# Issuing the fourth pair's store ahead of the load of the fifth four in a conditioned residual kernel

## The chip, the cores and the metric

One core of one Trainium2 chip runs the whole kernel. The metric is the device time of one execution in microseconds (us), as the median of several runs.

## The reference, cut to what matters

There are 128 batches, each an x of 128 channels by 1024 time steps in float32. Two layers follow each other; each adds to x a product of x with a 128x128 matrix that is picked per batch from a table (200 matrices for the first layer, 8 for the second), and the second adds a picked bias too.

```python
def _L0_cond_ref(x, conditions, weights):
    w = weights[conditions]
    return jnp.einsum('bct,bcd->bdt', x, w)

def _L1_cond_ref(x, subjects, weights, bias):
    w = weights[subjects]
    b = bias[subjects]
    out = jnp.einsum('bct,bcd->bdt', x, w)
    out = out + b[:, :, None]
    return out
x = x + _L0_cond_ref(x, itok_B_1_198, L0_cond_weights)
x = x + _L1_cond_ref(x, itok_B_0_7, L1_cond_weights, fside_8xS_0)
```

Every x is read from HBM once (64 MiB in all) and every result is written to HBM once (64 MiB).

## The kernel before, in words

**Tiling.** The 128 batches are 32 fours (a four is 4 batches, 2 MiB of x; `quad` in the code) or 64 pairs (2 batches, 1 MiB). A ring `xy` in SBUF holds 8 pairs, which are 4 fours; one turn of the ring is a round, and there are 4 rounds of 16 batches. Names like (r, q) give the round and the four in it, counted from 0, so the fifth four of the program is (1, 0): it is loaded into the ring's first four slots, where pairs 0 and 1 of round 0 were. The fourth pair of the program is pair 3 of round 0.

**The work on one batch.** TensorE multiplies the two picked matrices into one (`product`, L291), VectorE adds the parts that come from the residual (`sum_m`, L374), and TensorE multiplies x by the result in two halves of 512 columns into PSUM (`results`, L310). VectorE takes the left half back to `xy` and adds the bias (`left`, L382), ScalarE the right half (`right`, L406). The result stands in `xy` where x was, and is stored from there. GpSimd copies the picked matrices and biases for the pairs of later rounds (`pick`, L242 and L244).

**Transfers.** All transfers of x, of the results and of the first layer's matrices (`w_home<-w_t`, 64 KB each) are issued by SyncE (SP) in an order that is written out by hand, on one queue (the last two halves apart). SP works through its program strictly in order: while it waits in front of one transfer, nothing behind it is issued. A load into slots of the ring waits until the stores from these slots have landed (`load_quad_again`, L169, which waits on `stored[q]` and then issues at L148). A store waits until VectorE and ScalarE have written the results (`wait_out`, L153 to L157): `store_pair` (L164, issued at L166) for one pair, `store_quad` (L159, issued at L162) for a four. In front of the matrices' loads for a later pair (`load_w0`, L138, issued at L129), SP reads words that say which matrix is needed and whether the load is to be made (L123).

**The front.** In round 0 the first two fours are stored pair by pair (`BY_PAIR = 2`), all others as fours. The semaphore `stored[0]` counts the stores of pairs 0 and 1, `stored[1]` those of pairs 2 and 3, each 16 when it has landed. So the load of the fifth four, (1, 0), waits for the stores of pairs 0 and 1; the load of the sixth, (1, 1), waits for the stores of pairs 2 and 3. The lines that the change touches are L194 and L195, in the part written out by hand from L187 to L202. Behind it the loop of L203 keeps three fours' transfers on the way.

**What waits on the front's transfers.** TensorE's `results` of pair 0 of round 1 wait for the load of (1, 0), those of pair 2 of round 1 for the load of (1, 1). GpSimd's picks for pairs 2 and 3 of round 1 wait for `stored[1]` (L276).

Of the kernel before, what the change touches and what calls it, by code (L numbers as in the profile page):

```python
# [11 lines left out]
def conditioned_residual_kernel(nc, x, cond, w0_t, w1_bias, out):  # L12
# [11 lines left out]
    NQ, C, QB, T = x.shape  # L24
    B = NQ * QB
    N0, _, D = w0_t.shape
    N1 = w1_bias.shape[1]
    assert C == D == 128
# [15 lines left out]
    with ExitStack() as ctx:  # L44
# [65 lines left out]
        def pair_of(t, n, s):  # L110
            return t[n, :, (s % QUAD) * PAIR:(s % QUAD + 1) * PAIR, :].rearrange("c k t -> c (k t)")

        def stored_once(r, q):

            return r * 16 + (16 if q < BY_PAIR else 0)
# [4 lines left out]
        def _(sp):  # L120
# [17 lines left out]
            def load_w0(r, s, pairs=1):  # L138

                for n in range(s, s + pairs):  # L140
                    sp.wait_ge(w0_loaded[n], r * (PAIR * 16))
                b = r * ROUND_B + s * PAIR
                words = words_of(load_words[0:1, bass.ds(b, pairs * PAIR), :].rearrange("o b f -> o (b f)"))
                for k in range(pairs * PAIR):
                    load_one(b + k, s + k // PAIR, words[2 * k], words[2 * k + 1])

            def load_quad(r, q):
                sp.dma_start(slots(q), quad_of(x, r, q)).then_inc(x_loaded[q], 16)  # L148
# [4 lines left out]
            def wait_out(r, s):  # L153
                for k in range(PAIR):
                    b = s * PAIR + k
                    sp.wait_ge(left_out[b % YB], r * (ROUND_B // YB) + (b // YB + 1))  # L156
                    sp.wait_ge(right_out[b % YB], r * (ROUND_B // YB) + (b // YB + 1))  # L157
# [6 lines left out]
            def store_pair(r, s):  # L164
                wait_out(r, s)
                sp.dma_start(pair_of(out, r * QUADS + s // QUAD, s), xy[:, s, :, :].rearrange("c k t -> c (k t)"))\  # L166
                  .then_inc(stored[s // QUAD], 16)

            def load_quad_again(r, q):  # L169
                sp.wait_ge(stored[q], stored_once(r, q))  # L170
                load_quad(r, q)
# [19 lines left out]
            store_pair(0, 1)  # L191
            load_w0(1, 2)
            store_pair(0, 2)
            load_quad_again(1, 0)  # L194
            store_pair(0, 3)  # L195
            load_w0(1, 3)
            store_quad(0, 2)
            load_quad_again(1, 1)
# [31 lines left out]
        def _(pool):  # L230
            def pick(r, s):


                pool.wait_ge(w0_loaded[s], r * (PAIR * 16) + PAIR * 16)
                _, words = nc.values_load_multi_w_load_instructions(
                    pick_words[0:1, bass.ds(r * ROUND_B + s * PAIR, PAIR), :].rearrange("o b f -> o (b f)"),
                    engines=(mybir.EngineType.Pool,),
                    skip_runtime_bounds_check_because="each word is checked against its own range below")
                for k in range(PAIR):
                    home = nc.s_assert_within(words[2 * k], 0, B - 1)  # L240
                    i = nc.s_assert_within(words[2 * k + 1], 0, N1 - 1)
                    nc.gpsimd.tensor_copy(w0_pick[:, s, k, :],  # L242
                                          w0_home[:, bass.ds(home, 1), :].rearrange("k b c -> k (b c)"))
                    last = nc.gpsimd.tensor_copy(  # L244
                        j_pick[:, s, k, :], j_all[:, bass.ds(i, 1), :].rearrange("c n d -> c (n d)"))
                last.then_inc(picked, 1)

            def pick_first(s):


                _, words = nc.values_load_multi_w_load_instructions(
                    cond_words[0:1, 1, s * PAIR:(s + 1) * PAIR], engines=(mybir.EngineType.Pool,),
                    skip_runtime_bounds_check_because="each word is checked against its own range below")
                for k in range(PAIR):
                    i = nc.s_assert_within(words[k], 0, N1 - 1)
                    last = nc.gpsimd.tensor_copy(  # L256
                        j_pick[:, s, k, :], j_all[:, bass.ds(i, 1), :].rearrange("c n d -> c (n d)"))
                last.then_inc(picked, 1)
# [191 lines left out]
```

## Time and profile before

| | us |
|---|---|
| median of 3 runs | 343.29 (343.15 to 343.69) |
| the profiled execution's own time | 343.02 |
| its span in the trace | 341.2 |
| TensorE matmul busy | 265.8 (78% of the span) |
| VectorE busy | 126.2 (37%) |
| ScalarE busy | 96.9 (28%) |
| GpSimd busy | 65.3 (19%) |

The transfers move 140.80 MB at a mean of 413 GB/s. The profiled execution is one run, 0.27 us under the median of the timed ones; 1.8 us of its time lie outside the span (343.02 less 341.2). "DMA share" in a view of windows is the time that the packets begun in that window took, as a share of 16 DMA engines; it can stand a little above 1, as a packet is counted where it begins. "GB/s" is the bytes of these packets over the window. So a window with a share near 1 and a low GB/s holds packets that were slow, not engines that had nothing to do. The landing of a transfer is the moment when its semaphore has its full count.

### The profile page before, as it was taken

The numbers are of one execution on the slowest core, as the hardware profiler recorded it, in microseconds if no ns is written. First come the engines' busy times: TensorE is split into PE (matmuls) and PEld (weight loads), VectorE is DVE, ScalarE is ACT, GpSimd is POOL, SyncE is SP. The second block draws the span as 40 slices with busy tenths as digits, with TensorE's granted clock in tenths as the row PEclk, the third lists the DMA queues.
The fourth block names the chain that finished last, engine by engine and source line by source line (L and its number), as shares of the span: only waits on it lengthen the run. The fifth ranks groups of instructions, "written<-read, shape, count | busy, mean of one in ns | idle before, by whom it ended". The sixth has DMA issues, their size and how long they took to land.

```text
span 341.2 us, 4867 instructions
## 1 busy us (share of the span) xinstructions
PE 265.8 (78%) x774; PEld 128.7 (38%) x774; DVE 126.2 (37%) x202; ACT 96.9 (28%) x135; POOL 65.3 (19%) x249
## 2 busy tenths in 40 slices
PE   1799996888979798776887777887677987777980
PEld 1444453434434344333343333443333443333430
DVE  3155452342424334333433333433333433333440
ACT  1133341231413324222332224322233322223330
POOL 2400221132122211222111222111222111222000
PEclk9999998997979989999999999999999999999995
DMA  7999999999999999999999999999999999999993
GB/s 308 418 409 396 359 425 421 417 419 434 426 426 424 424 422 431 423 421 424 425 416 434 424 430 430 423 427 429 421 426 434 425 434 412 440 417 424 424 424 155
DMA packets 24058, 140.80 MB, mean 413 GB/s; under 512 B 2673, under 2 KB 14322, under 8 KB 15474
## 3 DMA queue, kind: packets, MB, share of 16 engines
q1 hardware_dynamic: 23760, 140.20, 99.1%
q10 hardware_dynamic: 290, 0.53, 0.4%
q14 instruction: 7, 0.06, 0.0%
q8 instruction: 1, 0.02, 0.0%
HBM read 76.03 MB, written 67.11 MB: 419 GB/s over the span
## 4 chain that ended last, share of the span: by engine, by line
DMA 60%; SPq 17%; PE 13%; issue 7%; ACT 0%; DVE 0%; DVEq 0%
DMA out<-xy 54%; PE y_ps L310 11%; SPq L129 9%; SPq L123 5%; DMA xy<-x 4%; DMA w_home<-w_t 2%; PE m_ps L291 2%; SPq L148 2%; ACT xy L406 0%; SPq L162 0%; SPq L151 0%; SPq L203 0%; SPq L156 0%; PE home_ps L324 0%; SPq L176 0%
## 5 line engine op out<-in xcount | busy, mean ns | idle before, releaser
L310 PE MATMUL y_ps<-xy,m_sb 128*128 128x512 f32 x512 | 244.8, 613 | 56.5 <-DMA xy<-x 55.4
L310 PEld LDWEIGHTS y_ps<-xy,m_sb 128*128 128x128 f32 x512 | 92.5, 195 | 159.9 <-issue 159.9
L406 ACT ACTIVATE xy<-y_ps,j_pick 128x512 f32<-128x512 f32 x128 | 87.9, 687 | 227.3 <-PE y_ps L310 227.3
L382 DVE TENSOR_SCALAR xy<-y_ps,j_pick 128x512 f32<-128x512 f32 x128 | 96.1, 750 | 151.3 <-PE y_ps L310 151.3
L242 POOL COPY w_pick<-w_home 128x128 f32 x112 | 32.8, 293 | 239.2 <-issue 239.2
L291 PEld LDWEIGHTS m_ps<-j_pick,w_pick 128*128 128x128 f32 x224 | 34.7, 196 | 28.6 <-issue 28.6
L374 DVE TENSOR_TENSOR m_sb<-m_ps,j_pick 128x256 f32<-128x256 f32 x64 | 27.1, 424 | 44.6 <-PE m_ps L291 44.6
L291 PE MATMUL m_ps<-j_pick,w_pick 128*128 128x128 f32 x224 | 34.5, 277 | 0.0
L244 POOL COPY j_pick<-j_all 128x129 f32 x112 | 33.0, 295 | 0.1
L406 ACT ACT_TABLE_LOAD x7 | 9.0, 1283 | 7.6 <-POOL j_pick L256 7.5
L291 PE MATMUL m_ps<-j_pick,w_home 128*128 128x128 f32 x32 | 5.7, 308 | 6.5 <-DMA w_home<-w_t 6.5
L291 PEld LDWEIGHTS m_ps<-j_pick,w_home 128*128 128x128 f32 x32 | 5.6, 223 | 10.4 <-issue 10.4
L256 POOL COPY j_pick<-j_all 128x129 f32 x16 | 4.7, 295 | 10.1 <-issue 9.6
L316 PE MATMUL cond_ps<-cond_row,ones 1*128 1x128 f32 x2 | 0.8, 480 | 2.4 <-DVE cond_row L345 2.4
L365 DVE TENSOR_TENSOR load_words<-home_ps,batch_less_b 1x128 int32<-1x128 f32 x1 | 0.3, 279 | 4.7 <-PE home_ps L324 4.7
L348 DVE TENSOR_TENSOR j_all<-j_all,eye 128x1024 f32<-128x1024 f32 x1 | 1.2, 1224 | 2.0 <-DMA j_all<-w_bias 2.0
L316 PEld LDWEIGHTS cond_ps<-cond_row,ones 1*128 1x128 f32 x2 | 0.5, 304 | 2.4 <-issue 2.4
L345 DVE CAST cond_row<-cond_words 1x128 f32<-1x128 int32 x1 | 0.2, 215 | 2.1 <-DMA cond_words<-cond 2.1
L324 PE MATMUL home_ps<-eye,home_less_b 128*1 128x128 f32 x2 | 0.6, 394 | 0.0
L317 PEld LDWEIGHTS cond_ps<-ones,cond_row 1*128 1x128 f32 x2 | 0.5, 328 | 0.0
L317 PE MATMUL cond_ps<-ones,cond_row 1*128 1x1 f32 x2 | 0.4, 277 | 0.0
L355 DVE TENSOR_SCALAR same<-cond_ps,cond_col 128x128 f32<-128x128 f32 x1 | 0.4, 351 | 0.0
(16 smaller groups left out, 2.8 us busy)
## 6 DMA issues: line engine op xcount, KB each, us to landing
xy<-x SPq DMA_DIRECT2D x30, 2048.0 KB, 15.0
out<-xy SPq DMA_DIRECT2D x29, 2048.0 KB, 14.9
w_home<-w_t SPq DMA_DIRECT2D x128, 64.0 KB
out<-xy SPq DMA_DIRECT2D x5, 1024.0 KB, 10.5
xy<-x SPq DMA_DIRECT2D x3, 1024.0 KB, 7.6
xy<-x SPq DMA_DIRECT2D x4, 256.0 KB, 13.3
j_all<-w_bias SPq DMA_DIRECT2D x1, 516.0 KB, 3.5
out<-xy SPq DMA_DIRECT2D x2, 256.0 KB, 5.0
```

The costliest lines, as they stand in the source:

```text
L123: return nc.values_load_multi_w_load_instructions(words, engines=(mybir.EngineType.SP,), min_val=0, max_val=N0 - 1, skip_runtime_bounds_ch ...
L129: sp.dma_start(w0_home[:, bass.ds(b, 1), :].rearrange("k b c -> k (b c)"), w0_t[bass.ds(i, 1), :, :].rearrange("n k c -> (n k) c"), cond=n ...
L148: sp.dma_start(slots(q), quad_of(x, r, q)).then_inc(x_loaded[q], 16)
L242: nc.gpsimd.tensor_copy(w0_pick[:, s, k, :], w0_home[:, bass.ds(home, 1), :].rearrange("k b c -> k (b c)"))
L244: last = nc.gpsimd.tensor_copy(j_pick[:, s, k, :], j_all[:, bass.ds(i, 1), :].rearrange("c n d -> c (n d)"))
L256: last = nc.gpsimd.tensor_copy(j_pick[:, s, k, :], j_all[:, bass.ds(i, 1), :].rearrange("c n d -> c (n d)"))
L291: last = nc.tensor.matmul(m_ps[:, s % MB, k * D:(k + 1) * D], w0_of_k, j_pick[:, s, k, 0:D], start=True, stop=True)
L310: nc.tensor.matmul(y_ps[:, b % YB, h, :], m_sb[:, s, k, :], xy[:, s, k, half(h)], start=True, stop=True).then_inc(y_ready, 1)
L316: nc.tensor.matmul(cond0_ps[:, 0:B], ones[:], cond0_row[:], start=True, stop=True)
L374: nc.vector.tensor_tensor(m_sb[:, s, :, :], m_ps[:, s % MB, 0:PAIR * D].rearrange("c (k d) -> c k d", k=PAIR), j_pick[:, s, :, 0:D], ALU.a ...
L382: nc.vector.tensor_scalar(xy[:, s, k, half(0)], y_ps[:, b % YB, 0, :], j_pick[:, s, k, D:D + 1], None, ALU.add).then_inc(left_out[b % YB], 1)
L406: nc.scalar.activation(xy[:, s, k, half(1)], y_ps[:, b % YB, 1, :], ACT.Identity, bias=j_pick[:, s, k, D:D + 1]).then_inc(right_out[b % YB ...
```

## The change

The store of pair 3 of round 0 moves one place up in SP's program: it stands in front of `load_quad_again(1, 0)`, whose wait and load now come behind it. No instruction is added or removed, and no wait changes its value.

```diff
             store_pair(0, 1)
             load_w0(1, 2)
             store_pair(0, 2)
+            store_pair(0, 3)
             load_quad_again(1, 0)
-            store_pair(0, 3)
             load_w0(1, 3)
             store_quad(0, 2)
             load_quad_again(1, 1)
```

On SP, in the part written out by hand, the place where the program changes, before and after (L166 is a pair's store, L148 a four's load, `stored0` is `stored[0]`):

```order
 L129 DMA w_home<-w_t 128x128
-L166 DMA out<-xy 128x2048 [waits left_out1,right_out1,right_out0,left_out0]
+L166 DMA out<-xy 128x2048 [waits left_out1,right_out1,right_out0,left_out0] x2
 L148 DMA xy<-x 128x4096 [waits stored0]
-L166 DMA out<-xy 128x2048 [waits left_out1,right_out1,right_out0,left_out0]
 L123 TENSOR_LOAD load_words [waits w0_loaded3]
```

The two pair stores, of pairs 2 and 3, now stand directly behind each other, and the load's wait on `stored[0]` comes behind both; the matrices of pair 3 of round 1 follow the load as before.

On SP a few instructions further on, in the changed kernel, the store of the four (0, 2) and the load of (1, 1), which waits for the moved store (`stored1` is `stored[1]`):

```order
L129 DMA w_home<-w_t 128x128
L162 DMA out<-xy 128x4096 [waits left_out1,right_out1,right_out0,left_out0]
L148 DMA xy<-x 128x4096 [waits stored1]
L123 TENSOR_LOAD load_words [waits w0_loaded5,w0_loaded4]
L129 REGISTER_ALU
```

Nothing moved here: these instructions stand in the same order as before. The order of TensorE, VectorE, ScalarE and GpSimd is the same in both kernels.

## Rows read from the trace of the kernel before

**Rows 1.** Chain that ended last, whole span, share of the span by line

```profile
DMA out<-xy 54%; PE y_ps L310 11%; SPq L129 9%; SPq L123 5%; DMA xy<-x 4%; DMA w_home<-w_t 2%; PE m_ps L291 2%; SPq L148 2%; ACT xy L406 0%; SPq L162 0%; SPq L151 0%; SPq L203 0%; SPq L156 0%; PE home_ps L324 0%; SPq L176 0%
```

**Rows 2.** Waits of TensorE, whole span: us in total, times, longest us

```profile
PE y_ps L310 <- DMA xy<-x: 55.4, 26, 3.0
```

**Rows 3.** Windows: PE, PEld, DVE, ACT, POOL busy (count), PEclk, DMA share, GB/s

```profile
27.00:35.00 8.00, 8.00 (x26) 4.00 (x25) 3.85 (x6) 2.94 (x5) 0.16 (x1) 1.00 1.06 423
35.00:42.00 7.00, 7.00 (x24) 3.65 (x23) 3.80 (x6) 2.06 (x3) 1.97 (x8) 1.00 0.98 343
42.00:62.00 20.00, 17.00 (x48) 8.42 (x48) 7.34 (x12) 6.78 (x9) 4.25 (x16) 0.91 1.02 425
62.00:314.00 252.00, 201.11 (x590) 96.17 (x588) 94.71 (x148) 74.43 (x104) 52.08 (x197) 0.98 1.01 426
```

**Rows 4.** One transfer each, tile xy on SP: its issue, and its time to landing

```profile
L166 SPq DMA_DIRECT2D out<-xy x1: 343/343/343, 23.9 to 23.9; - x1
...
DMA to landing us min/median/max: 9.8/9.8/9.8
...
L166 SPq DMA_DIRECT2D out<-xy x1: 343/343/343, 27.3 to 27.3; - x1
...
DMA to landing us min/median/max: 9.2/9.2/9.2
...
L148 SPq DMA_DIRECT2D xy<-x x1: 351/351/351, 33.7 to 33.7; - x1
...
DMA to landing us min/median/max: 8.6/8.6/8.6
...
L166 SPq DMA_DIRECT2D out<-xy x1: 344/344/344, 34.2 to 34.2; - x1
...
DMA to landing us min/median/max: 10.6/10.6/10.6
...
L148 SPq DMA_DIRECT2D xy<-x x1: 345/345/345, 51.4 to 51.4; - x1
...
DMA to landing us min/median/max: 15.7/15.7/15.7
```

**Rows 5.** Timeline of SP: start us, us, line, operation, tiles

```profile
35.34 1.12 SPq L129 DMA_DIRECT2D w_home<-w_t  x2
38.93 0.34 SPq L162 DMA_DIRECT2D out<-xy  x1
44.82 0.35 SPq L148 DMA_DIRECT2D xy<-x  x1
47.66 2.62 SPq L129 DMA_DIRECT2D w_home<-w_t  x4
50.46 0.34 SPq L162 DMA_DIRECT2D out<-xy  x1
63.04 1.04 SPq L148 DMA_DIRECT2D xy<-x  x1
```

**Rows 6.** Waits of SP from 31 to 34 us

```profile
SPq L148 <- DMA out<-xy: 6.1, 1, 6.1
```

**Rows 7.** Timeline of ScalarE: the right halves that complete pairs 3 and 7

```profile
30.39 0.69 ACT L406 ACTIVATE xy<-y_ps,j_pick 128x512 f32<-128x512 f32 x1 [1.48 <-PE y_ps L310]
...
45.91 0.69 ACT L406 ACTIVATE xy<-y_ps,j_pick 128x512 f32<-128x512 f32 x1 [1.48 <-PE y_ps L310]
```

**Rows 8.** Timeline of TensorE, batches 15 and 16, and the first of load (1, 1)

```profile
43.99 3.60 PE L310 MATMUL y_ps<-xy,m_sb 128*128 128x512 f32 x8
...
56.63 2.78 PE L310 MATMUL y_ps<-xy,m_sb 128*128 128x512 f32 x4 [3.00 <-DMA xy<-x]
```

**Rows 9.** Windows inside the stretch from 35 us on, columns of rows 3

```profile
35.00:37.00 2.00, 2.00 (x9) 1.14 (x8) 1.18 (x2) 0.69 (x1) 1.10 (x5) 1.00 1.08 360
37.00:39.00 2.00, 2.00 (x6) 0.95 (x5) 0.75 (x1) 0.69 (x1) 0.87 (x4) 1.00 0.96 369
39.00:41.00 2.00, 2.00 (x9) 1.04 (x8) 0.95 (x2) 0.69 (x1) 0.00 (x0) 1.00 1.00 307
```

## The prediction

> **What bounds the kernel now.** I read the chain of waits first. More than half of it is "DMA out<-xy", a store on its way to its landing, and most of the rest is SP's own issuing [rows 1]. That alone doesn't say whether the transfers are late because the queue is full or because SP issues late, so the next view is the waits of TensorE: in the whole span it waits 55.4 us for loads of x, 26 times, never for more than 3.0 us [rows 2]. TensorE has that much room; it doesn't set the end. The windows settle it. From 62 to 314 us the DMA engines are filled (share 1.01) and move 426 GB/s, in the stretch from 42 to 62 us 425 [rows 3]. A kernel whose DMA engines are never idle ends when the bytes are through, and the order of the bytes alone is worth nothing. What can be worth something is a stretch with a lower rate, and the windows hold one such: from 35 to 42 us 343 GB/s at a share of 0.98 [rows 3]. The share says that the engines were not idle; the packets took longer.
>
> Which transfer is slow there follows from the landings. The pair stores issued at 23.9 and 27.3 us land at 33.7 and 36.5. The load of the fifth four is issued at 33.7, as soon as the first of these has landed, and lands at 42.3; the store of pair 3, issued behind it at 34.2, lands at 44.8 [rows 4]. The queue is served in the order of issue, so the load had the engines from about 36.5 to 42.3, 5.8 us for 2 MiB, which at 426 GB/s take 4.9 us. When it was issued, only 36.5 - 33.7 = 2.8 us of work stood ahead of it. The load at 63.0 us had the previous load ahead of it, which landed at 51.4 + 15.7 = 67.1, so 4.1 us [rows 4, 5], and in its time, as in all of 62 to 314 us, the rate was normal. The load of the fifth four is thus the one that met the emptiest queue, and the one with slow packets.
>
> **The change part by part.**
>
> *The store goes out earlier.* Pair 3 is complete when its last right half is, at 30.39 + 0.69 = 31.08 us [rows 7]. SP had been through with the store of pair 2 since 27.3 + 0.34 = 27.6 us and stood in the wait for `stored[0]`, 6.1 us in all, until 33.7 [rows 4, 6]. So the moved store is issued near 31.2 us instead of 34.2, 3.0 us earlier, and its wait costs SP nothing: it ends before the wait on `stored[0]` would.
>
> *The load's issue stays, its place in the queue doesn't.* The stores of pairs 0 and 1 are ahead of the moved one in the queue, so `stored[0]` is full at 33.7 as before. But now 1 MiB more is ahead: the store of pair 2 lands at 36.5, that of pair 3 some 2.5 us later (44.8 - 42.3 of before, [rows 4]), at 39.0. The load meets 39.0 - 33.7 = 5.3 us of queue, more than the 4.1 us at which the load of 63.0 us ran at the normal rate.
>
> *What the load's later place costs.* It lands at 39.0 + 4.9 = 43.9 us at the normal rate, 39.0 + 5.8 = 44.8 at the old one. TensorE needs it when it is through with batch 15: the eight matmul records from 43.99 us are half batch 15, half batch 16, so at about 43.99 + 3.60/2 = 45.8 [rows 8]. The cover is 1.0 to 1.9 us, so this costs nothing. Were it gone, TensorE would pay out of the 3.00 us that it waits at 56.63 us for the next load anyway [rows 8].
>
> *What comes earlier behind it.* `stored[1]` is full at 39.0 instead of 44.8. SP reaches the wait for it after the store of (0, 2), which still needs its results and stays at 38.93 [rows 5]. So the load of (1, 1) goes out near 39.4 instead of 44.82, the four matrix loads of 47.66 us with it, and the store of (0, 3) when pair 7 is complete, 45.91 + 0.69 = 46.6, instead of at 50.46 [rows 5, 7]. The two matrix loads at 35.34 us stay there or go out half a microsecond earlier. The queue is deeper from 39 us on, but in the same order of bytes, and from 42 us on the rate was already 425. Price of all this: nothing, as the DMA engines were filled there.
>
> *The slow stretch.* This is the one term. If the load's packets run at the normal rate, the bytes of 35 to 42 us, 7.0 us at 343 GB/s, take 7.0 x 343 / 426 = 5.64 us, so **1.36 us** are saved, and since the engines stay filled behind, everything behind moves up by this much. The trace of before doesn't show what made the packets slow, so the bounds: at least 0 (they stay as slow), and at most all that the stretch lacks to the rate around it, which is this 1.36. The landings give a second reading of that: from 33.7 to 44.8 us 4 MiB land in 11.1 us, which at 426 GB/s take 9.85, so 1.25 us [rows 4]. I take the end of 1.36, by the rows that stand next to the slow one on either side (423 before it, 425 behind it, [rows 3]), since the queue that the load meets is as deep as that of later loads.
>
> A rule speaks against it. The Trainium skill, "HBM Reference", section "Specifications (TRN2)", puts the effective bandwidth of a core at about 358 GB/s, while it says that a core streaming alone measures well above that. By 358 as the limit, 343 would be nearly all there is to get, and the gain 7.0 x (1 - 343/358) = 0.3 us, an estimate from that page; the 426 GB/s over 252 us [rows 3] go against it as a limit here.
>
> **The sum.** Against the profiled execution: 343.02 - 1.36 = 341.7 us, span 341.2 - 1.36 = 339.8. That execution is 0.27 us under the median of the runs, so for the median: 343.29 - 1.36 = **341.9 us**, 0.4% less. About 0.2%, 0.7 us, is what a measurement of this kernel can tell from no change.
>
> **The rivals.**
>
> *A, no change: the slow packets stay.* They may be slow for a cause that the queue's depth doesn't touch: where in HBM the fifth four lies, or that a four's load follows directly on pair stores, which it does after the change too. Then the same bytes go through in the same time in another order: 343.3 us, within 342.7 and 343.9. For it: there is only one such load in the trace, so depth is a guess from one case. Against it: its packets are slow in two bursts, 360 GB/s from 35 to 37 us and 307 from 39 to 41, with 369 between [rows 9], which is no steady property of an address. A kindred rule is in the Trainium skill, "DMA: Bandwidth & Descriptors", section "Issuing engines are not separate DMA queues": all DMAs run on the same 16 engines. By that, an order in a filled queue is worth 0, and the time 343.3; the windows agree wherever the rate is 425, and differ only in the slow stretch.
>
> *B, slower: SP's issues beside the load make its packets slow.* The two bursts come each within about a microsecond after issues: the store at 34.2 and the two matrix loads at 35.34, then the store at 38.93 [rows 4, 5, 9]. After the change the load runs from 39.0 to about 44, and beside it fall the store at 38.93, the load of (1, 1) at 39.4, and four matrix loads. If the lowest rate of before, 307 [rows 9], then held not for 2 us but for the load's whole 2 MiB, it would take 2.10 MB / 307 = 6.8 us instead of 4.9, and if the store behind it (2 MiB, four matrix issues beside it) lost as much again, the loss would be 3.8 us instead of 1.36: slower by up to 2.4 us, 345.7; with the load alone by 0.5, 343.8. It decides against the old order from a loss of 1.36 + 0.7 = 2.1 us on. Against it: from 42 to 62 us four matrix loads and two stores and loads are issued beside transfers at 425 [rows 3, 5], and later loads, with issues beside them in the same way, are not slow. The middle of this case is 344.4.
>
> *C, the moved store waits and holds the load up.* If pair 3 were complete only after 33.7 us, SP would stand in `wait_out` while the queue runs dry. It is complete 2.6 us before that [rows 7], so this is left out.
>
> **How the numbers follow.** The forecast has 0.52: the slow stretch is real and the depth is the one thing in which its load differs from all later ones. Its own range is 341.5 (the whole term, and 0.4 of scatter, as much as the runs' highest lies over their median) to 342.6 (half of the term). A has 0.34, B 0.14. The range has to hold 8 in 10: 341.4 to 343.9 takes in the forecast, nearly all of A, and the mild end of B; about 0.11 of B's upper part and 0.04 below are left out. Faster by over 0.2% (under 342.6) 0.50, within 0.2% 0.37, slower 0.13: the forecast's lower end gives a little to the middle, as does B's mild end.
>
> **What the profile after would show.** The pair stores issued near 27.3 and 31.2 us; the load of (1, 0) issued at 33.7 and landed at 43.9; the load of (1, 1) issued at 39.4; the store of (0, 3) at 46.7, landed 1.4 us before the 62.1 of now; the windows from 35 to 42 us and from 42 to 50 us at 415 GB/s or more; TensorE's wait in front of batch 20 shorter than 3.00 us. The forecast is wrong if a window of about 340 GB/s goes along with the load to its new place, 39 to 45 us (A), or spreads beyond 45 us (B). If the front comes out 1.4 us earlier and the end doesn't, then the engines weren't filled all the way, and the first loads late in the loop would show where it was given back.

## The result and the profile after

The changed kernel takes 342.70 us (median of 13 runs, 342.28 to 343.36), the kernel before in the same series 343.69 us (343.15 to 344.25). The ratio is 0.9978, with a 95% interval from 0.9971 to 0.9985, or 0.76 us less (the two medians are 0.99 us apart). Two later series gave 0.9977 (0.9966 to 0.9987) and 0.9977 (0.9966 to 0.9988). The forecast was 341.9 us, 1.36 us less. The direction held, but little more than half of the gain arrived; it lies just over the 0.2% that the forecast set as clear, with an interval (0.15 to 0.29%) on both sides of it. The stated range (341.4 to 343.9) held the time by its width: 342.70 lies just outside the forecast's own 341.5 to 342.6 and at the edge of rival A's 342.7 to 343.9. So the time alone doesn't tell the forecast from A; the traces do.

The windows of the changed kernel, over the stretch of [rows 3] and on to the end:

```profile
27.00:35.00 8.00, 8.00 (x26) 4.10 (x25) 4.02 (x7) 2.75 (x4) 0.00 (x0) 1.00 1.04 419
35.00:42.00 7.00, 7.00 (x23) 3.58 (x23) 3.11 (x6) 2.75 (x4) 3.21 (x12) 1.00 1.04 434
42.00:50.00 8.00, 8.00 (x26) 4.01 (x25) 4.10 (x7) 4.03 (x5) 1.07 (x4) 1.00 1.00 417
...
62.00:314.00 252.00, 206.70 (x585) 98.81 (x583) 93.23 (x146) 73.10 (x102) 52.79 (x198) 0.95 1.01 426
314.00:326.00 12.00, 10.92 (x35) 5.36 (x34) 5.03 (x8) 3.81 (x6) 0.74 (x3) 1.00 0.96 397
326.00:335.00 9.00, 5.12 (x12) 1.90 (x11) 2.68 (x4) 2.37 (x4) 0.00 (x0) 1.00 0.99 404
335.00:341.20 6.20, 0.00 (x0) 0.00 (x0) 0.00 (x0) 0.00 (x0) 0.00 (x0) 0.54 0.11 42
```

The last three in the kernel before:

```profile
314.00:326.00 12.00, 10.41 (x33) 5.33 (x34) 4.60 (x7) 3.10 (x5) 1.06 (x4) 1.00 1.01 418
326.00:335.00 9.00, 5.14 (x12) 1.92 (x11) 2.67 (x4) 2.39 (x4) 0.00 (x0) 0.95 1.00 414
335.00:341.20 6.20, 0.00 (x0) 0.00 (x0) 0.00 (x0) 0.00 (x0) 0.00 (x0) 0.50 0.18 70
```

The slow stretch is gone: 434 GB/s from 35 to 42 us where [rows 3] had 343. Yet both profiled executions span 341.2 us. The bytes that went through early are missing at the end: 12 x 21 + 9 x 10 + 6.2 x 28 = 0.52 MB less in the last three windows, which at 426 GB/s are 1.2 us. So most engines had less left to do in the last stretch, and the execution didn't end sooner. (The one of before, 343.02 us, lies below all 13 timed runs, that of after, 343.00, above most of its own; the difference of the two is no measure of the gain.)

The issues on SP's timeline in the changed kernel, with the fifth four's load as one transfer:

```profile
28.05 4.22 SPq L166 DMA_DIRECT2D out<-xy  x2
33.85 0.34 SPq L148 DMA_DIRECT2D xy<-x  x1
35.35 1.14 SPq L129 DMA_DIRECT2D w_home<-w_t  x2
39.69 0.34 SPq L162 DMA_DIRECT2D out<-xy  x1
40.09 0.66 SPq L148 DMA_DIRECT2D xy<-x  x1
42.95 3.16 SPq L129 DMA_DIRECT2D w_home<-w_t  x4
47.45 0.34 SPq L162 DMA_DIRECT2D out<-xy  x1
```

```profile
L148 SPq DMA_DIRECT2D xy<-x x1: 345/345/345, 33.8 to 33.8; - x1
...
DMA to landing us min/median/max: 10.3/10.3/10.3
```

The first row merges the two pair stores, issued at 28.05 and 31.9 us. All issues lie within 0.8 us of where the forecast put them, and the load of the fifth four lands at 33.8 + 10.3 = 44.1 (43.9 forecast).

**Where the time went.** A transfer's semaphore gets 16 increments, and the trace holds the time of each. The Trainium skill, "DMA: Bandwidth & Descriptors", section "Why a DMA increments its semaphore by 16 and not by 1", says that a transfer runs on up to 16 DMA engines that finish independently, that the semaphore counts them, and that only the full count means that all has landed. The traces agree: 16 increments per transfer of x, up to 6.8 us apart in the table's last loads. Their median tells of the middle engine, the last one is the landing:

```
us from the span's start    load (1, 1)      last round's pair load   last increment
                            median / last    median / last            of the run
before, first trace         54.62 / 56.41    318.65 / 323.36          340.84
before, e1                  54.50 / 56.13    318.63 / 323.97          341.44
after, first trace          53.27 / 55.97    317.03 / 323.34          340.82
after, e2                   53.16 / 54.78    317.12 / 322.93          340.44
after, e15                  53.30 / 55.30    317.21 / 323.38          340.86
```

The middle engine is 1.3 us earlier at the load of (1, 1) and 1.5 us at the end of the loop: the forecast term, and it lasts. The last engine is 0.9 us earlier at first and 0.45 at the end (means of three traces against two; single ones scatter by up to 1.2 us at first and 0.6 at the end). More traces say the same: at the load issued near 300 us, nine traces of the new order (after, e2, e8 to e12, e15, e16) against three of the old (before, e1, e6) give 1.6 us for the middle engine and 0.7 for the last. Followed from load to load, the last one's gain is 1.2 us near 86 us and 0.6 by 160 us, and it stays between 0.5 and 0.7 from there on. The last engine lies 4.7 to 6.3 us behind the middle one at the loop's end, and its landing is what TensorE waits for in front of its matmuls, and SP in front of the loads into the same slots.

### The profile page after: what moved, and what is told of

It reads as the page before. It is cut to its first block, busy times and chain, and to the rows that moved or that the text cites. A ratio compares the mean times of both kernels' runs of the same rounds, so it can differ in the third digit from the quotient of the medians.

```text
span 341.2 us, 4867 instructions
## 1 busy us (share of the span) xinstructions
PE 272.9 (80%) x774; PEld 131.8 (39%) x774; DVE 126.3 (37%) x202; ACT 97.0 (28%) x135; POOL 65.8 (19%) x249
## 4 chain that ended last, share of the span: by engine, by line
DMA 61%; SPq 16%; PE 13%; issue 7%; ACT 0%; DVE 0%; DVEq 0%
DMA out<-xy 54%; PE y_ps L310 11%; SPq L129 9%; SPq L123 5%; DMA xy<-x 4%; DMA w_home<-w_t 2%; PE m_ps L291 2%; SPq L148 2%; ACT xy L406 0%; SPq L162 0%; SPq L151 0%; SPq L203 0%; SPq L156 0%; PE home_ps L324 0%; SPq L176 0%
## 5 line engine op out<-in xcount | busy, mean ns | idle before, releaser
L310 PE MATMUL y_ps<-xy,m_sb 128*128 128x512 f32 x512 | 251.4, 627 | 49.2 <-DMA xy<-x 48.2
L310 PEld LDWEIGHTS y_ps<-xy,m_sb 128*128 128x128 f32 x512 | 94.6, 200 | 155.1 <-issue 155.1
L291 PEld LDWEIGHTS m_ps<-j_pick,w_pick 128*128 128x128 f32 x224 | 35.7, 200 | 30.2 <-issue 29.7
```

The source lines that it names most:

```text
L291: last = nc.tensor.matmul(m_ps[:, s % MB, k * D:(k + 1) * D], w0_of_k, j_pick[:, s, k, 0:D], start=True, stop=True)
L310: nc.tensor.matmul(y_ps[:, b % YB, h, :], m_sb[:, s, k, :], xy[:, s, k, half(h)], start=True, stop=True).then_inc(y_ready, 1)
```

## The experiments

All ratios are against the kernel before.

### Is the slow stretch real, and does it go away? (e1, e2)

The two kernels unchanged, profiled again, the changed one also timed.

> The kernel before, profiled a second time. Theory (the load of the fifth four has slow packets because it meets only 2.8 us of queue): the window from 35 to 42 us again at 343 GB/s, within 15. Rival (a chance disturbance of the one trace): the window at 415 or more, or the slow stretch somewhere else. On the end: the last landings should again be one or a few DMA engines' alone, the last of 16 increments of a four's store more than 3 us behind the first by 300 us (4.3 in the first trace).

> The changed kernel, profiled and timed a second time. Theory: 35 to 42 us at 434 GB/s, within 15, and a time 0.7 to 1.0 us under before (0.9971 to 0.9980). The middle DMA engine about 1.4 us earlier than in the trace of before at 300 us, the last one earlier by less, because the end is set by one late engine. Rival (the whole 1.36 us arrives at the end, and the measured 0.9978 was an accident): ratio 0.9960.

The window from 35 to 42 us, first of the kernel before, then of the changed one:

```profile
35.00:42.00 7.00, 7.00 (x23) 3.55 (x22) 3.13 (x6) 2.75 (x4) 1.92 (x8) 1.00 0.99 348
```

```profile
35.00:42.00 7.00, 7.00 (x23) 3.55 (x22) 3.69 (x6) 2.26 (x4) 3.22 (x12) 1.00 1.03 434
```

Both came as the theory had them (0.9977). The stretch belongs to the order of the issues, not to one execution, and the gain to the end is not 0.9960.

### Is it the depth of the queue? (e3, e7, e4)

In the new order, SP is held back in front of the load of the fifth four, by a wait on a result that is ready at 36.7 us (e3) or 35.0 us (e7):

```diff
             store_pair(0, 3)
+            sp.wait_ge(right_out[0], 6)
             load_quad_again(1, 0)
```

In e7 the added line is `sp.wait_ge(right_out[1], 5)`. In e4 the order is the old one, and an extra load of 1 MiB goes ahead:

```diff
             store_pair(0, 2)
+            sp.dma_start(extra[:], pair_of(x, 1, 0)).then_inc(extra_loaded, 16)
             load_quad_again(1, 0)
             store_pair(0, 3)
```

> The changed kernel, with the load of the fifth four held back until the right half of batch 10 is written (36.7 us), so that it again meets about 2.4 us of queue, now that of pair 3's store, in the new order. Theory (depth of the queue at the load's issue): the slow packets come back, the window from 39 to 45 us falls to 350 GB/s within 25, the load lands 0.8 to 1.3 us later than in the changed kernel, and the gain is lost: ratio 0.9990 to 1.0010 against before. Rival (the order, load ahead of pair store, or the place beside SP's issues at 34 to 36 us made the packets slow): the window from 39 to 45 us stays at 415 or more and the ratio at 0.9978.

> The changed kernel, with the load of the fifth four held back until the right half of batch 9 is written (about 35.0 us), so that it meets about 3.9 us of queue, between 2.0 to 2.8 us, where the packets were slow, and 5.2, where they were not. Theory (depth, with little in between, since the load of 63 us ran at the normal rate on 4.1 us): the window from 39 to 45 us at 400 GB/s or more, and a ratio of 0.9970 to 0.9985. If depth acts in proportion, the window is at about 370 and the ratio at 0.9990 to 1.0000.

> The kernel before in its own order, with one extra load of 1 MiB of x into a buffer of its own, issued behind pair 2's store and ahead of the load of the fifth four. It moves 1 MiB more than the kernel before. Theory (depth): the load of the fifth four now meets 5.2 us of queue and its packets are not slow, 35 to 44 us at 415 GB/s or more; the middle engine ends 2.46 - 1.36 = 1.1 us later than before, the time 0.9 to 1.7 us above before (1.0026 to 1.0050), as the late engine gets less of the 1.36. Rival (the order, load ahead of pair store, makes it slow): the slow stretch stays, only 2.5 us later, and the time is the full 2.46 us above before, 1.0072.

The windows: 39 to 45 us of e3, 39 to 45 us of e7, 35 to 42 us of e4.

```profile
39.00:45.00 6.00, 6.00 (x22) 3.13 (x21) 3.04 (x5) 2.06 (x3) 1.06 (x4) 1.00 0.97 331
```

```profile
39.00:45.00 6.00, 6.00 (x21) 3.14 (x20) 2.61 (x4) 2.46 (x4) 1.06 (x4) 1.00 0.99 354
```

```profile
35.00:42.00 7.00, 7.00 (x24) 3.64 (x23) 3.47 (x6) 2.42 (x4) 2.14 (x8) 1.00 1.04 438
```

The issue of the load and its landing, in e3 and in e7:

```profile
L148 SPq DMA_DIRECT2D xy<-x x1: 346/346/346, 36.8 to 36.8; - x1
...
DMA to landing us min/median/max: 8.9/8.9/8.9
```

```profile
L148 SPq DMA_DIRECT2D xy<-x x1: 345/345/345, 35.8 to 35.8; - x1
...
DMA to landing us min/median/max: 9.3/9.3/9.3
```

Put together, with the landing of the transfer ahead of the load less the load's issue as the queue that it meets:

```
kernel           queue met, us   from the landing ahead to the load's own, us   ratio
e3               2.0             6.8                                            1.0020 (1.0008 to 1.0031)
before, e1       2.8, 2.7        5.8, 6.0                                       1
e7               3.3             6.0                                            0.9997 (0.9988 to 1.0006)
e4               5.0             5.3                                            1.0056 (1.0044 to 1.0069)
after, e2        5.3, 5.4        5.0, 4.9                                       0.9978, 0.9977
```

With the queue shallow again the slow packets come back in the new order, and with it deep they go away in the old one. The packets themselves show it: the load's 128 packets of 16 KB took 0.74 to 0.78 us each in the mean in e3, before, e1, e6 and e7, where the first of them began 1.0 to 1.5 us after the load's issue, and 0.62 us in e4, after, e2 and e15, where it began 3.2 to 3.7 us after it. (A landing comes later than the last packet, so the queue of the table is somewhat longer than what the engines had left to do.) e3 lost more than its expectation allowed: it meets less queue than the kernel before did and ends 0.7 us behind that. e7 went against the expectation that there is little in between: 3.3 us of queue are still too few, and it is the second reading, with 354 against the 370 named there. (That expectation leaned on the prediction's 4.1 us, which is a misreading; see below.) In e4 1 MiB more, 2.46 us at the rate of the filled queue, cost 1.9 us (1.5 to 2.4); it lies over the range of the theory (0.9 to 1.7) and under the rival's 2.46, while its window is plainly the theory's. Its increments say why: at the last round's pair load (median 319.43, last 325.40) the middle engine is 0.7 us later than in the three traces of the old order, the last one 1.7 us. The time follows the last one. What makes the packets slow in a shallow queue no trace here shows; that depth decides, at 2.0 to 3.3 against 5.0 us and more, is shown.

### Is it SP's issues beside the load? (e6)

```diff
-            load_w0(1, 3)
             store_quad(0, 2)
             load_quad_again(1, 1)
+            load_w0(1, 3)
```

> The kernel before with the two matrix loads of pair 3 of round 1 moved behind the load of (1, 1), so that SP issues nothing between 34.6 and 38.9 us. Theory (depth): the load of the fifth four still meets 2.8 us of queue, the window from 35 to 42 us stays at 343 GB/s, within 15, and the time at that of before, 0.9990 to 1.0015. Rival B of the prediction (SP's issues beside the load make its packets slow): the window from 35 to 39 us, 364 before, rises to 400 or more, and the time falls by 0.3 to 0.7 us, 0.9980 to 0.9990.

```profile
35.00:39.00 4.00, 4.00 (x14) 2.01 (x13) 1.93 (x3) 1.45 (x3) 1.85 (x8) 1.00 1.04 340
35.00:42.00 7.00, 7.00 (x24) 3.59 (x23) 3.09 (x6) 2.75 (x4) 1.85 (x8) 1.00 1.00 346
```

With nothing issued from 34.4 to 39.7 us the packets were as slow, and the ratio is 1.0008 (0.9997 to 1.0019). The mechanism of rival B is out.

### Does the last engine set the end? (e5, e9, e13, e14)

One extra transfer that runs on a single DMA engine, in the changed kernel, behind the load of (1, 1). e5 has 127 rows of 512 bytes; e9 has 17 rows of 4 KB:

```diff
             load_quad_again(1, 1)
+            sp.dma_start(extra[0:17, :], x[1, 0:17, 0, :]).then_inc(extra_loaded, 16)
             load_w0_of(1, 2)
```

e13 and e14 read two and three time rows of the same 17 channels (8 and 12 KB).

> The changed kernel with one extra DMA of 127 rows of 512 bytes of x, into a buffer of its own, behind the load of (1, 1). The Trainium skill, 'DMA: Bandwidth & Descriptors', section 'Why a DMA increments its semaphore by 16 and not by 1', puts a transfer of 127 partitions on one DMA engine; whether it did shows in the landings that follow, where one of the 16 increments should come late. 127 packets at the 0.027 us that such packets take in the traces are 3.4 us. Theory (the end is set by one late engine, which lies 4 to 6 us behind the rest by 300 us): if the extra packets fall on another engine, the end doesn't move, ratio against before 0.9965 to 0.9990, as without them. Rival (the engines share the work of a filled queue evenly, as the prediction's sum took it): 3.4 us on one engine delay every landing behind, and the end by up to 3.4 us, 1.0050 to 1.0085; if the packets fell on the late engine by chance, the same.

> The changed kernel with one extra DMA of 17 rows of 4 KB of x, into a buffer of its own, behind the load of (1, 1); e5 with fewer packets, so that SP isn't held up. The Trainium skill, 'DMA: Bandwidth & Descriptors', section 'Why a DMA increments its semaphore by 16 and not by 1', puts such a transfer on one engine, the lowest-numbered. 17 packets of 4 KB are some 2.6 us on it. Theory (the end is set by one late engine, 4 to 6 us behind the middle one at 300 us): the extra packets fall on another engine and the end doesn't move, 0.9965 to 0.9990 against before. Rival (every engine sets the end alike, or this is the late one): about 2.6 us later, 1.0040 to 1.0065.

> As the 17 rows of 4 KB on one engine, but rows of 8 KB: about 5.2 us on that engine, a little less than the late engine's 5 to 6 us behind the middle one at 300 us. Theory (the end is set by the engine that is last, and only by it): the end stays, or moves by up to 0.7 us, 0.9960 to 1.0000 against before. Rival (the engines share the end's time, and 17 rows of 4 KB were only too few to see, 2.6 / 16 = 0.16 us): 0.3 us later than the changed kernel, 0.9985 within 0.0010; so the next run has to tell them apart.

> As before with rows of 12 KB: about 7.8 us on one engine, more than the late engine's 5 to 6 us. Theory: this engine is now the last one, and the end moves by 7.8 less the late engine's 5 to 6, so 1.5 to 3 us later than the changed kernel, 1.0020 to 1.0065 against before. Rival (engines share the time): 0.5 us later than the changed kernel, 0.9990 within 0.0010.

e5 couldn't tell theory and rival apart. SP's timeline shows why:

```profile
40.68 0.46 SPq L201 DMA_DIRECT2D extra<-x  x1
43.64 11.33 SPq L131 DMA_DIRECT2D w_home<-w_t  x4
55.15 0.34 SPq L164 DMA_DIRECT2D out<-xy  x1
```

The issue of the next matrix loads took 11.3 us, the store behind went out at 55.15 instead of 47.45, and the engines ran dry (306 GB/s at a share of 0.83 from 50 to 62 us). Its 1.0108 (1.0094 to 1.0121) tells of SP, not of the engines.

e9 is the clean one: the extra transfer's semaphore was updated at the issue and only once more, at 55.82 us, 2.6 us after the middle engine was through with the load ahead of it (53.19). So it did run on one engine, for 2.6 us. The ratio is 0.9965 (0.9952 to 0.9978): the end didn't move, and the rival named for e9, that every engine sets the end alike, is out. An even share of the 2.6 us would be 0.16 us, too little to see in the time.

The increments of e13 and e14 settle the even share. How far the two latest engines lie behind the middle one:

```
us behind the middle engine       e13                   e14
load that landed near 76, 79 us   2.5 and 4.7           0.4 and 5.4
load that landed near 200, 203    4.0 and 4.6           2.8 and 5.3
last round's pair load            4.6 and 6.0           5.3 and 5.3
```

One engine stays 4.6 us behind in e13 and 5.1 to 5.4 in e14, from 76 and 79 us to the end of the loop; another falls behind steadily and overtakes it in e13 after 240 us. The one that stays is there from the store behind the extra transfer on, so it has the extra work. The extra work stays with its engine, and the others take no share of it in 240 us: the rival, an even share, is out.

The times of e13 and e14 tell less. With 5.2 us (e13) the ratio is 1.0000 (0.9989 to 1.0011), 0.8 us over the changed kernel of the same series, at the edge of what was expected; with 7.8 us (e14) it is 1.0088 (1.0069 to 1.0107), 3.8 us over it and more than the 1.5 to 3 us expected. But the middle engine lost as much: at the last round's pair load it comes at 318.11 and 321.58, 1.0 and 4.5 us later than in the changed kernel (317.12, the mean of the table's three), the last one 0.9 and 3.7 us later. So the cost is a loss of all engines in the front, and not that of an engine which has become the last at the end. The windows of e14 show where:

```profile
50.00:62.00 12.00, 9.73 (x29) 4.27 (x27) 4.61 (x7) 4.02 (x6) 0.00 (x0) 1.00 1.02 419
62.00:72.00 10.00, 3.97 (x8) 2.03 (x8) 1.18 (x2) 0.79 (x2) 2.18 (x8) 0.81 0.85 322
```

The landings came 8 us behind the middle engine there (last increment of the load of (1, 2) at 72.48, median 64.50), SP issued the next loads that much later, and the other engines had nothing left to do: a share of 0.85. That is 10 x (1 - 322/426) = 2.4 us for all of them. In e13 they didn't stand still, but their packets were slow, from 62 to 76 us, first in e13 and then in the changed kernel (e15):

```profile
62.00:76.00 14.00, 8.90 (x19) 4.11 (x18) 3.10 (x5) 1.64 (x3) 3.27 (x12) 0.76 1.01 376
```

```profile
62.00:76.00 14.00, 9.53 (x28) 4.23 (x26) 4.94 (x8) 3.53 (x6) 3.21 (x12) 1.00 1.03 418
```

SP issued its next store and load at 63.07 and 64.06, when the middle engine was through with the load ahead of them (63.67): that looks like a shallow queue again, for all but the late ones, though no run tests it here.

### Can the last engine be spared? (e10, e11, e12)

In the changed kernel the store of (3, 0) is split by rows, into 120 and 8 (e10), 104 and 24 (e11), 88 and 40 (e12):

```diff
-            store_quad(ROUNDS - 1, 0)
+            wait_out(ROUNDS - 1, QUAD - 1)
+            sp.dma_start(quad_of(out, ROUNDS - 1, 0)[0:120, :], slots(0)[0:120, :]).then_inc(stored[0], 16)
+            sp.dma_start(quad_of(out, ROUNDS - 1, 0)[120:C, :], slots(0)[120:C, :]).then_inc(rest_stored, 16)
```

> The changed kernel with the store of the four (3, 0), in the last round, split into 120 rows and 8 rows. By the same section of the Trainium skill the 120 rows go over 15 engines and the 8 over the 8 lowest-numbered, so the highest-numbered engine is spared 8 packets of 16 KB, 4.9 us, and 8 others get one more, 0.6 us. Theory (one late engine sets the end): if the spared one is the late one, the last increment of the loads behind lands 1 to 4 us earlier and the time falls by 0.7 to 3 us more, 0.9890 to 0.9960; if not, it rises by 0 to 0.6 us against the changed kernel, 0.9975 to 1.0000. Rival (a filled queue's end is set by the bytes of all engines): no change beyond 0.3 us either way, 0.9970 to 0.9990.

> As the split into 120 and 8 rows, but into 104 and 24: by that section 13 engines get the first part and 12 of them two more packets each, so the three highest-numbered engines are spared 4.9 us. Theory: if the late engine is one of these three, the time falls by 0.7 to 3 us against the changed kernel, 0.9890 to 0.9960; if not, it rises by up to 1.2 us (two packets more on the late one), 0.9980 to 1.0015.

> As the split into 120 and 8 rows, but into 88 and 40: by that section 11 engines get the first part and 10 of them four more packets each, so the five highest-numbered engines are spared 4.9 us and ten get 2.4 us more. Theory: if the late engine is among the five, the time falls against the changed kernel by 0.7 to 2 us, 0.9920 to 0.9960, less than in a split that loads the others less; if not, it rises by up to 2.4 us, 1.0000 to 1.0050.

The ratios are 1.0031 (1.0019 to 1.0043), 1.0023 (1.0013 to 1.0033) and 1.0050 (1.0036 to 1.0065): all slower, by 0.8 to 1.7 us against the kernel before, the first two over and the third at the edge of what was expected for a late engine that isn't spared. Engines were spared: of the last round's pair load one increment comes early in e10, three in e11 and five in e12, at 314.8 to 315.6 us, where the first of after came at 316.57. That is as many as were to be spared, so the engine that lies 6 us behind wasn't among them. The last increment came at 324.31, 324.45 and 325.58, later than the 323.34 of after. The splits themselves cost: the middle engine comes at 319.98, 319.80 and 319.41 instead of 317.12, 2.3 to 2.9 us later, where the expectations counted 0.6, 1.2 and 2.4 us of added packets; no trace here shows why. They give no better kernel, and they leave open which engine is late.

### Does the earlier load of the sixth four matter? (e8, e15, e16)

```diff
             store_quad(0, 2)
+            sp.wait_ge(x_loaded[0], 16)
             load_quad_again(1, 1)
```

> The changed kernel, with the load of (1, 1) held back until that of (1, 0) has landed (about 43.9 us), so that it and what stands behind it go out nearly when they did before the change (44.8 us). Theory (what goes out earlier behind the moved store is worth nothing, the gain is the fifth four's packets): ratio 0.9970 to 0.9985, 35 to 42 us at 434 GB/s, as in the changed kernel. Rival (part of the gain comes from the earlier load of (1, 1), and is lost here): 0.9985 to 1.0000.

> The changed kernel once more, beside the others of this call: 0.9965 to 0.9990 against before; 35 to 42 us at 434 GB/s, within 15; the middle engine at the load issued near 300 us at 309.8, the last one at 314.9, within 0.3 each (seven traces of this order so far).

> The changed kernel with the load of (1, 1) held back until that of (1, 0) has landed, once more, as its first timing (0.9991, from 0.9979 to 1.0003) left open whether part of the gain is lost by it. Theory (the gain is the fifth four's packets alone): the ratio of the changed kernel in this call, within 0.0010. Rival (the earlier load of (1, 1) gives part of it): 0.0010 to 0.0020 over that of the changed kernel.

e8 gave 0.9991 (0.9979 to 1.0003), in the rival's range, with an interval that reaches into the theory's. Repeated beside the changed kernel (e15, 0.9977, 0.9966 to 0.9988) it gave 0.9982 (0.9967 to 0.9997) in e16, within 0.0010 of it, as the theory has it. (e15 itself came as expected, but for its last engine near 300 us, at 315.3 instead of 314.9 within 0.3.) Both traces with the late load have the high rate from 35 to 42 us (437 GB/s), and the last increment of the run at 340.5 and 340.6 us, where the changed kernel has 340.4 to 340.9. So the slow stretch goes away without the earlier load of (1, 1). How much of the gain hangs on that load is not settled: 0.2 us by e16, 0.5 by e8 (0.0005 and 0.0014).

## Why the prediction was right in part

**What bounds the kernel** held: a filled queue at 426 GB/s from 62 to 314 us before and after.

**The issues.** The moved store went out at 31.9, 3.0 forecast and 2.3 found ahead of its old 34.2 [rows 4]; its wait hid in SP's, of which 1.6 of 6.1 us [rows 6] are left:

```profile
SPq L148 <- DMA out<-xy: 1.6, 1, 1.6
```

The load of (1, 1) went out 4.7 us earlier, the store of (0, 3) 3.0 us, each 0.7 to 0.8 less than forecast. The load of the fifth four landed before TensorE came to it, so its later place cost nothing; TensorE's wait before the next four shrank from 3.00 us [rows 8] to 1.80:

```profile
56.20 1.96 PE L310 MATMUL y_ps<-xy,m_sb 128*128 128x512 f32 x4 [1.80 <-DMA xy<-x]
```

**The slow stretch** held as a rate and as a cause: 434 GB/s where 426 was taken, and depth decides (e3, e4, e7). That the 5.3 us would be enough was in part luck. The prediction leaned on a load that ran at the normal rate on 4.1 us of queue, the one issued at 63.0 us, and that is a misreading: the store issued at 61.50 us [rows 5] stood ahead of it as well.

```profile
L162 SPq DMA_DIRECT2D out<-xy x1: 1267/1267/1267, 61.5 to 61.5; - x1
...
DMA to landing us min/median/max: 11.7/11.7/11.7
```

It landed at 73.2, so that load met 10.2 us. The least that a later load met in the trace of before is 6.6 us, at the load of (1, 1), issued at 44.82 behind a store that landed at 51.37. So the later loads met more than 5.3 us, and that trace left open where between 2.8 and 6.6 us the packets become normal. The runs put it between 3.3 and 5.0.

**The step that failed** is the one behind it: "since the engines stay filled behind, everything behind moves up by this much". The term of 1.36 us was mis-sized, as what the end gets of it. It was worked out from GB/s and share, which are sums over 16 engines. The middle engine did move up by 1.3 to 1.6 us. But a landing is the last engine's, and the last engine, 4.7 to 6.3 us behind the middle one by the end, moved up by 0.45 to 0.7 in the traces; the timed end moved by 0.76 to 0.79 us. e4 shows the same the other way round (middle 0.7, last 1.7, time 1.9 us later), e9 that 2.6 us more on another engine cost nothing, and e13 that the engines don't share their work. The prediction's own sign, that an end which doesn't follow the front means engines that weren't filled, missed too: they stayed filled (426 GB/s at a share of 1.01), and the last engine got less already in the front. The store of (0, 3), forecast to land 1.4 us before its 62.1, landed at 61.61 in the first trace, while its middle increment came 1.4 us earlier (59.02 instead of 60.38). The trace of before held this too: at the last round's pair load its 16 increments are 5.0 us apart.

**The rivals.** A (the packets stay slow) is out by every trace of the new order. B (SP's issues) is out by e6. The rule of a core's share of 358 GB/s (Trainium skill, "HBM Reference", "Specifications (TRN2)") was no limit here: 434 GB/s in the very stretch, and its 0.3 us under the gain found. The prediction's reading that an order in a filled queue is worth nothing, which it took from all DMAs running on the same 16 engines (Trainium skill, "DMA: Bandwidth & Descriptors", "Issuing engines are not separate DMA queues"), agrees with the traces where the queue was deep, and not where it was shallow.

What stays open: why one engine falls behind, by 2.9 to 4.2 us between the table's two loads, which one it is, and why it got less of the saved time than the others. In e14, where the others' pause had let it come within 0.4 us of the middle one by 79 us, it is 4.5 us behind again at the load that landed near 314 us.

## What to carry to other kernels

In a kernel that is bound by its transfers, look for windows with a full share and a low rate, and at how much queue the slow transfer met when it was issued; moving an already possible store in front of a wait can fill it. Size the gain by the last of the engines' increments, not by the mean rate: what speeds up 15 engines moves the end only as far as the sixteenth. A transfer that makes one engine late by 5 us or more can cost the others too, as SP then issues late (e13, e14). And a wait that SP would stand in anyway is a free place for whatever is ready.

## What was not expected of the hardware

A load that met 2.0 to 3.3 us of queue took 5.8 to 6.8 us for 2 MiB instead of 4.9 to 5.3, with the engines busy all the time. One DMA engine drifts, as far as increments without an engine's number can tell: the 16 increments of one transfer were 1 us apart at 30 us and 5 to 7 us at 320 us, in every trace of the two kernels, and there the last one alone lies 2.3 to 3.6 us behind the next. And a transfer whose 127 rows all went to one engine held up SP's next issues for 11.3 us, where one of 17 rows did not.
